# The first sixteen weight chunks in another order, a fourth code slot, the input loaded in eight pieces, and partial products behind the v matmul

**Profiler page.** How to read it: one execution, slowest core, us unless ns; L and a number is a source line. 1 busy time by engine, 2 the same in 40 slices (tenths; PEclk the granted TensorE clock), 3 DMA queues, 4 the chain that set the end, 5 groups by cost and what they waited for, 6 DMA issues and landing times.

```text
span 514.0 us, 7457 instructions
## 1 busy us (share of the span) xinstructions
PE 482.7 (94%) x2248; PEld 391.7 (76%) x2248; DVE 375.4 (73%) x707; ACT 291.0 (57%) x539; POOL 276.3 (54%) x255
## 2 busy tenths in 40 slices
PE   2488989999999999999999999999998999999995
PEld 1246668888888888888888888888886788888884
DVE  6979889847897887997979964884567946466433
ACT  6879868756655775765665733636586512333021
POOL 4786766776655775766665754756299210110001
PEclk9999999999999999999999999999999999999998
DMA  7664532613323332332433201730000000000011
GB/s 213 215 238 133 154 85 84 181 46 102 98 74 97 102 114 92 106 119 83 124 104 94 71 1 53 248 141 1 1 1 0 2 1 22 22 20 22 1 42 41
DMA packets 21415, 43.01 MB, mean 84 GB/s; under 512 B 3328, under 2 KB 3456, under 8 KB 21120
## 3 DMA queue, kind: packets, MB, share of 16 engines
q1 hardware_dynamic: 21152, 42.16, 26.6%
q0 software_dynamic: 224, 0.38, 0.3%
HBM read 40.42 MB, written 2.10 MB: 83 GB/s over the span
## 4 chain that ended last, share of the span: by engine, by line
PE 84%; DVE 4%; issue 4%; ACT 3%; POOL 1%; ACTq 0%; DVEq 0%; POOLq 0%
PE bank L1114 74%; PE bank L1282 2%; PE bank L1127 2%; PE bank L1402 1%; PE bank L1174 1%; ACT prob L1070 1%; PE bank L1136 1%; DVE rmax L1666 0%; ACT pT_hi L887 0%; PE bank L1162 0%; DVE bn L1620 0%; DVE pT_lo L1459 0%; PE bank L1315 0%; ACT eb_hi L887 0%; PE bank L1171 0%
## 5 line engine op out<-in xcount | busy, mean ns | idle before, releaser
L790 POOL TENSOR_TENSOR wf<-value,scale 128x512 f32<-128x512 f32 x50 | 64.6, 1291 | 70.4 <-DVE value L1491 70.1
L1114 PE MATMUL bank<-x_hi,gu_hi 128*128 128x512 f32 x224 | 88.5, 395 | 0.0
L1114 PE MATMUL bank<-x_lo,gu_hi 128*128 128x512 f32 x224 | 87.3, 390 | 0.0
L1114 PE MATMUL bank<-x_hi,gu_lo 128*128 128x512 f32 x224 | 87.3, 390 | 0.0
L870 POOL TENSOR_TENSOR rstd<-veps,neg_half 128x1 f32<-128x1 f32 x24 | 13.2, 550 | 110.8 <-issue 104.6
L895 ACT ACTIVATE bank<-code 128x512 f32<-128x512 int32 x124 | 68.7, 585 | 0.0
L1455 DVE TENSOR_TENSOR xs<-bank,xs 128x512 f32<-128x512 f32 x56 | 38.5, 687 | 23.9 <-PE bank L1114 23.4
L1469 DVE SCALAR_TENSOR_TENSOR low<-bent,bank 128x512 f32<-128x512 f32 x62 | 42.3, 682 | 12.0 <-ACT bank L895 7.4
L1114 PEld LDWEIGHTS bank<-x_hi,gu_lo 128*128 128x128 f32 x224 | 42.1, 188 | 8.8
L1114 PEld LDWEIGHTS bank<-x_lo,gu_hi 128*128 128x128 f32 x224 | 42.1, 188 | 7.9
L1114 PEld LDWEIGHTS bank<-x_hi,gu_hi 128*128 128x128 f32 x224 | 42.1, 188 | 7.9
(11 more groups left out here) (228 smaller groups left out, 1163.7 us busy)
## 6 DMA issues: line engine op xcount, KB each, us to landing
code<-codes SPq DMA_DIRECT2D x62, 256.0 KB, 2.7
scale<-scales SPq DMA_DIRECT2D x100, 128.0 KB, 3.0
xs<-xT SPq DMA_DIRECT2D x2, 1024.0 KB, 7.4
ea_raw<-ex_A SPq DMA_DIRECT2D x1, 2048.0 KB, 9.7
eb_raw<-ex_B SPq DMA_DIRECT2D x1, 2048.0 KB, 8.7
out<-rows SPq DMA_DIRECT2D x8, 256.0 KB, 2.0
bgu_raw<-loB_gu SPq DMA_DIRECT2D x1, 896.0 KB, 5.8
wqkv_raw<-w_qkv SPq DMA_DIRECT2D x1, 768.0 KB, 4.3
```

Of the source, the lines that this page charges most:

```text
L790: pool.tensor_tensor(w, v, scale[:, i % RING_CODES, :], ALU.mult).then_inc(scaled_done, 1)
L1114: last = nc.tensor.matmul(ps, a, b, start=start and i == 0 and n == 0, stop=stop and i == len(terms) - 1 and n == 2)
```

**Timings so far.**

| what | before |
|---|---|
| time, median of 3 runs | 517.43 us (516.74 to 517.47) |
| the profiled execution | 515.85 us, span 514.0 us |
| busy TensorE, VectorE, ScalarE, GpSimd | 482.7, 375.4, 291.0, 276.3 us |
| share of TensorE in the chain that ended last | 84% |
| loads of codes (256 KB each) | 62, 2.7 us from issue to landing (median) |
| loads of x | 2 of 1024 KB, 7.4 us |

**Task.**

```python
def _dequant(codes, scales):
    w = NF4[codes]                                  # table of 16 values
    ...                                             # times scales, by blocks of 64

def _L0_attn_ref(x, ...):
    q, k, v = (lin_lora(x, dequant(codes_attn[i], ...), A[i], B[i]) for i in range(3))
    attn = (q + k + v) / 3.0
    o = lin_lora(attn, dequant(codes_attn[3], ...), A[3], B[3])
    x1 = x + o
    g, u = lin_lora(x1, ...), lin_lora(x1, ...)     # 1792 wide, dequantized too
    d = lin_lora(silu(g) * u, ...)
    return x1 + d
# then: the same kind of weight (ffn), attention, a mixture of 64 small experts
```

**Modification.** The o chunks are mixed with the first q, k and v. In the front the items of a chunk stand in one fixed order, with the items on acc, m1 and o at new places in it: m1 between "mid" and "clip", acc between "low" and "out". The front has four code slots instead of three; x comes in eight loads of 256 KB, each with a semaphore of its own and at a set chunk; the other early loads are set to chunks too, and the two of o's low-rank part go ahead of the others on GpSimd's queue with a semaphore of their own. The last two pieces of x are split behind the front. On TensorE the three partial products of the stage before all stand behind the matmul that adds v.

```diff
-    chunks = [("o", k) for k in range(KT)] + [(m, i) for i in range(KT) for m in "qkv"]
+    chunks = [("o", 0), ("o", 1), ("q", 0), ("o", 2), ("k", 0), ("o", 3), ("v", 0)]
+    chunks += [(m, i) for i in range(1, KT) for m in "qkv"]
...
+FRONT = 4 * KT
+RING_FRONT = 4
 RING_CODES = 3
...
-XSPLIT_AFTER = [6, 7, 8, 9, 11, 12, 13, 14]
+XSPLIT_AFTER = [7, 9, 10, 12, 13, 15]
+EXTRA_LOADS = {6: ["x0"], 8: ["x1"], 9: ["x2"], 11: ["x3"], 12: ["x4"], 13: ["x5", "gate_a"], 14: ["gate_b"],
+               15: ["x6"], 16: ["x7"], 18: ["down"]}
...
     order.append(("low", CHUNKS[0]))
-    for j in range(4 * KT):
-        half(CHUNKS[j], 0)
+    merge_at = {2: 0, 3: 1, 5: 2, 7: 3}
+    for j in range(FRONT):
+        order.append(("mid", CHUNKS[j]))
+        if j in merge_at:
+            order.append(("omerge", merge_at[j]))
+        if j in (10, 13):
+            order.append(("m1", (j - 10) // 3))
+        order += [("clip", CHUNKS[j]), ("low", CHUNKS[j + 1])]
+        if j in merge_at:
+            order.append(("osplit", merge_at[j]))
+        if j in (8, 11, 14):
+            order.append(("acc", (j - 8) // 3))
+        order.append(("out", CHUNKS[j]))
         if j == 3:
             order.append(("eyes", 0))
-        half(CHUNKS[j], 1)
         if j in XSPLIT_AFTER:
             order.append(("xsplit", XSPLIT_AFTER.index(j)))
-    due.clear()
...
-    alone(("g", 0))
-    order.append(("acc", KT - 1))
-    alone(("u", 0), 0)
-    order.append(("bprep", 0))
-    alone(("u", 0), 1)
-    order += [("bprep", 1), ("m1", KT - 1)]
-    alone(("g", 1), 0)
-    order += [("x1", 0), ("x1", 1)]
+    order += [("mid", ("g", 0)), ("m1", KT - 2), ("clip", ("g", 0)), ("low", ("u", 0)), ("out", ("g", 0)), ("xsplit", 6),
+              ("mid", ("u", 0)), ("acc", KT - 1), ("clip", ("u", 0)), ("low", ("g", 1)), ("out", ("u", 0)), ("bprep", 0),
+              ("mid", ("g", 1)), ("clip", ("g", 1)), ("m1", KT - 1), ("bprep", 1), ("xsplit", 7), ("x1", 0), ("x1", 1)]
     alone(("g", 1), 1)
...
+        def code_slot(j):
+            return j % RING_FRONT if j < FRONT else (j - FRONT) % RING_CODES
...
+        def code_before(j):
+            return max(m for m in range(j) if code_slot(m) == code_slot(j))
...
+            for j in range(RING_FRONT):
+                load_code(j)
+                if j >= 2:
+                    load_scale(CHUNKS[j - 2])
+            for j, c in enumerate(CHUNKS):
+                if j < RING_FRONT:
+                    continue
+                for name in EXTRA_LOADS.get(j, []):
+                    load_extra(name)
...
+                sp.wait_ge(mid_done, code_before(j) + 1)
+                sp.wait_ge(top_ready, code_before(j) + 1)
+                load_code(j)
...
-                if i:
-                    pe.wait_ge(m1hi_done, i)
-                    pe.wait_ge(m1lo_done, i)
-                    pe.wait_ge(xhi_done, i)
-                    pe.wait_ge(xlo_done, i)
-                    partial(i - 1, 0)
                 pe.wait_ge(sum_done, i + 1)
                 nc.tensor.matmul(acc_ps[:, :], unit_eye[:, :], wf[:, CHUNKS.index(("k", i)) % RING_W, :],
...
                                  start=False, stop=True).then_inc(acc_ready, 1)
                 if i:
-                    partial(i - 1, 1)
-                    partial(i - 1, 2)
+                    pe.wait_ge(m1hi_done, i)
+                    pe.wait_ge(m1lo_done, i)
+                    pe.wait_ge(xhi_done, i)
+                    pe.wait_ge(xlo_done, i)
+                    for r in range(KT - 1):
+                        partial(i - 1, r)
```

More of the change, by code:

```diff
@@ L196, in alone @@
         due.clear()
-    alone(("g", 0))
-    order.append(("acc", KT - 1))
-    alone(("u", 0), 0)
-    order.append(("bprep", 0))
-    alone(("u", 0), 1)
-    order += [("bprep", 1), ("m1", KT - 1)]
-    alone(("g", 1), 0)
-    order += [("x1", 0), ("x1", 1)]
+    order += [("mid", ("g", 0)), ("m1", KT - 2), ("clip", ("g", 0)), ("low", ("u", 0)), ("out", ("g", 0)), ("xsplit", 6),
+              ("mid", ("u", 0)), ("acc", KT - 1), ("clip", ("u", 0)), ("low", ("g", 1)), ("out", ("u", 0)), ("bprep", 0),
+              ("mid", ("g", 1)), ("clip", ("g", 1)), ("m1", KT - 1), ("bprep", 1), ("xsplit", 7), ("x1", 0), ("x1", 1)]
     alone(("g", 1), 1)
-    order += [("merge", ("g", 0)), ("x1", 2), ("split", ("g", 0)), ("dprep", 0), ("x1", 3), ("merge", ("u", 0))]
+    order += [("merge", ("g", 0)), ("x1", 2), ("split", ("g", 0)), ("dprep", 0), ("x1", 3),
+              ("merge", ("u", 0))]
     alone(("u", 1), 0)
@@ L364, in build @@
         code = at("code", 0, [P, RING_CODES, 512], I32)
+        code_fourth = at("code_fourth", 128, [P, 512], I32)
         scale = at("scale", 6, [P, RING_CODES, 512])
@@ L488, in build @@
         hid_ps = bank[6:8]
-        codes_in = [sem(f"codes_in{i}") for i in range(RING_CODES)]
+        codes_in = [sem(f"codes_in{i}") for i in range(RING_FRONT)]
         scale_in = [sem(f"scale_in{i}") for i in range(RING_CODES)]
         sqkv_in = sem("sqkv_in")
-        x_in = sem("x_in")
+        x_in = [sem(f"x_in{n}") for n in range(NB * KT)]
         eye_in = sem("eye_in")
+        olora_in = sem("olora_in")
         lora_in = sem("lora_in")
+        rows_in = sem("rows_in")
         lorad_in = sem("lorad_in")
@@ L608, in build, with code_uses, code_at @@
         LAST = ("mix", TT - 1)
+        def code_slot(j):
+            return j % RING_FRONT if j < FRONT else (j - FRONT) % RING_CODES
+        def code_uses(j):
+            return sum(code_slot(m) == code_slot(j) for m in range(j + 1))
+        def code_before(j):
+            return max(m for m in range(j) if code_slot(m) == code_slot(j))
+        def code_at(j):
+            return code_fourth[:, :] if code_slot(j) == RING_CODES else code[:, code_slot(j), :]
         def split_no(c):
@@ L704, in _, with load_code, load_scale @@
         def _(sp):
[L706 to L712, removed]
+            def load_code(j):
+                sp.dma_start(code_at(j), codes[j]).then_inc(codes_in[code_slot(j)], 16)
+            def load_scale(c):
+                i = SCALED.index(c)
+                if i >= RING_CODES:
+                    sp.wait_ge(scaled_done, CHUNKS.index(SCALED[i - RING_CODES]) + 1)
+                src = scales[i].unsqueeze(1).to_broadcast([2, QB, 512])
+                for g in range(2):
+                    sp.dma_start(scale[g * QB:(g + 1) * QB, i % RING_CODES, :],
+                                 src[g]).then_inc(scale_in[i % RING_CODES], 16)
@@ new lines, in load_extra @@
+            def load_extra(name):
+                if name[0] == "x":
+                    n = int(name[1:])
+                    b, k = n // KT, n % KT
+                    sp.dma_start(xs[:, b, k, :], xT[:, k, b * SEQ:(b + 1) * SEQ]).then_inc(x_in[n], 16)
+                elif name == "gate_a":
+                    sp.dma_start(low_rows[:, 1:6], stack_low).then_inc(rows_in, 16)
+                    sp.dma_start(agu_raw[:, :, :], loA_gu).then_inc(agu_in, 16)
+                elif name == "gate_b":
@@ L713, in _ @@
                     sp.dma_start(bgu_raw[:, :], loB_gu).then_inc(bgu_in, 16)
[L714 to L717, removed]
+                else:
                     sp.dma_start(la_d[:, :], loA_d).then_inc(lorad_in, 16)
                     sp.dma_start(lb_d[:, :, :], loB_d).then_inc(lorad_in, 16)
-                    sp.dma_start(low_rows[:, 1:6], stack_low).then_inc(lorad_in, 16)
+            for j in range(RING_FRONT):
+                load_code(j)
+                if j >= 2:
+                    load_scale(CHUNKS[j - 2])
@@ L724, in _ @@
                     sp.dma_start(lb_f[:, :], loB_f).then_inc(loraf_in, 16)
[L725 to L737, removed]
+                sp.wait_ge(mid_done, code_before(j) + 1)
+                sp.wait_ge(top_ready, code_before(j) + 1)
+                load_code(j)
+                if j == 5:
+                    load_scale(("o", 2))
+                elif j == 6:
+                    load_scale(("o", 3))
+                elif j >= FRONT:
+                    load_scale(c)
             sp.wait_ge(unit_ready, 2 * NF)
@@ L762, in _ @@
         def _(pool):
+            pool.dma_start(la_o[:, :], loA_o).then_inc(olora_in, 16)
+            pool.dma_start(lb_o[:, :], loB_o).then_inc(olora_in, 16)
             pool.dma_start(sc_qkv[:, :, :], scales_qkv).then_inc(sqkv_in, 16)
             pool.dma_start(ident[:, :], eye).then_inc(eye_in, 16)
-            pool.dma_start(la_o[:, :], loA_o).then_inc(lora_in, 16)
-            pool.dma_start(lb_o[:, :], loB_o).then_inc(lora_in, 16)
             pool.dma_start(la_qkv[:, :], loA_qkv).then_inc(lora_in, 16)
@@ L799, in _ @@
                         pool.wait_ge(scaled_done, j + 1)
-                        pool.tensor_tensor(w, w, wf[:, (j - 1) % RING_W, :], ALU.add).then_inc(sum_done, 1)
+                        pool.tensor_tensor(w, w, wf[:, CHUNKS.index(("q", c[1])) % RING_W, :], ALU.add).then_inc(sum_done, 1)
                 elif kind == "xsplit":
```

(20 more changed lines are left out.)

**Forecast.** TensorE was taken as busy from about 70 us, the front ahead of it as paced by VectorE. Some 3.5 to 4 us of gaps and 0.9 us in the last stage summed to about 4.5 us: 513.0 us, between 510.5 and 516.2.

**After the run.** Change in run time: -0.38%.

| what | before | changed |
|---|---|---|
| time, median of 5 runs | 517.12 us (516.50 to 517.47) | 515.07 us (514.04 to 515.29) |
| ratio, 95% interval | | 0.9962, 0.9948 to 0.9975 |
| profiled execution, span | 515.85 us, 514.0 us | 515.06 us, 513.3 us |
| busy TensorE, VectorE, ScalarE, GpSimd | 482.7, 375.4, 291.0, 276.3 us | 482.9, 375.2, 291.2, 276.5 us |

What follows compares the result with a forecast made beforehand.

Steps and rivals of the forecast that it cites:

- the gain that was forecast: Front, ahead of TensorE's stretch from about 70 us: gaps closed and last stage shortened, about 4.5 us in sum.
- o's low-rank product: VectorE in the front: its 0.63 us wait for this product goes, as the product's loads are now first.
- the late code load: VectorE's 1.29 us wait, from ScalarE's 2.04 us wait behind a megabyte of x; fourth slot and split x close it.
- The step on the partial product: Last stage: the 0.93 us partial product ahead of k and v moves into the wait for acc's split, 0.9 us gained.
- The step that failed: VectorE up to the last v chunk: of 7.5 us of gaps, some 3.5 to 4 us are taken off.
- The statement that the wait for m1 would mostly stay: VectorE's 1.55 us wait mostly stays: low-clock product still takes 5.08 us, and as many operations stand between.
- The low clock of the first product: TensorE's first m1 product: still at the low clock, still taking its 5.08 us.
- The rival named in the prediction: TensorE's high clock a stage later: product 5.08 instead of 2.98 us, some 6 us lost, 519.0 us; slower given 0.08.

**Why the prediction was right in its direction and wrong in its size.**

**The main cause.** The change brings the decoding of the first v chunk forward by 2.06 us, and the new order of VectorE and ScalarE gives most of it back at the next step: in it the split of acc (q + k + v) stands behind the clip of its chunk and the first step of the next one, and the first product of m1 starts only 0.56 us earlier. With that one item put back ahead of clip in the first three stages, and all else of the change kept, the kernel took 511.70 us, a ratio of 0.9905 to the kernel before against 0.9960 and 0.9962 of the change as it was made. That is 4.8 us faster than before, about the gain that was forecast; the place of one item kept about half of it back. (Some 0.4 us between these two kernels lies in the first product, which took 5.04 us with the item put back and 5.46 as the change was made; that may be chance.)

The timelines of ScalarE and TensorE in the changed kernel show how:

```profile
28.92 0.61 ACT L940 ACTIVATE bent<-code 128x512 f32<-128x512 int32 x1
29.44 0.58 ACT L940 ACTIVATE bank<-code 128x512 f32<-128x512 int32 x1
29.96 0.57 ACT L932 ACTIVATE wq_hi<-bank 128x512 fp32r<-128x512 f32 x1
```

```profile
26.77 2.07 PE L1215 MATMUL bank<-wf,unit_eye 128*128 128x512 f32 x2 [2.23 <-POOL wf L840]
```

The v matmul is over at 28.84 us. ScalarE, which makes the high half of acc, takes its items in the order of the list and is still at a "mid" when the bank is ready and then does the two operations of "low"; it reaches `wq_hi` at 29.96, 1.1 us after the bank was ready. VectorE's half follows at 31.02 us, behind its own clip and low. In the kernel before, ScalarE waited for that bank and copied it at once; with acc ahead of clip it copied it at 28.90 us.

**What was right.** The two waits that the change was to close are closed: o's low-rank product (0.63 us) and the late code load (1.29 us) no longer hold VectorE up. The step on the partial product was right too in its size: forecast 0.9 us in the last stage (from the third m1 to the fourth), measured 0.8 (7.99 against 8.81 us, and 8.82 with that part alone undone). What it left out is that this did not pay on its own: with the partial products moved in the kernel before and nothing else changed, the time was 516.69 against 516.43 us. In that run's trace GpSimd splits a piece of x between k and v, the v matmul waits 1.04 us for it, TensorE's granted clock falls to 0.50, the low level, and a stage stretches to 10.70 us; what each of the two costs was not separated.

**The step that failed.** The prediction took 3.5 to 4 us of VectorE's gaps up to the last v chunk as gained, as if VectorE set the pace and a closed gap stayed closed. It did not follow the path from the first v chunk to acc. On VectorE eight operations stand between the two in the new order and five stood there before: the merge of the last o chunk, a clip and a "low" came in, and the path took 6.11 us instead of 4.60. Behind it a loop sets the pace: m1 of one stage, some items of ScalarE and VectorE, acc of the next stage, a product on TensorE, the next m1. A gap that is closed ahead of m1 opens again at m1, where it grew from 1.55 to 2.83 us. Over the same 63 steps the gaps went from 6.9 to 6.6 us, and the last v chunk was decoded 0.95 us earlier. With acc ahead of clip they are 3.7 us and it is decoded 3.85 us earlier, which is what the prediction took for granted. In the loop the new order gave with one hand and took with the other: from m1 to acc 4.57 us instead of 4.20, from acc to m1 4.72 instead of 5.08, together 9.28 us before and 9.29 after. With acc ahead of clip the first part is 3.17 us and the loop 8.76 and 8.57.

The second wait also shows what a gap's length is worth. In the kernel with only the partial products moved, one execution had the code in time and the first v chunk 1.43 us earlier than the kernel before (25.54 against 26.97 us), yet acc came only 0.27 us earlier (31.30 against 31.57), since GpSimd was still at a split of o's weights.

The Trainium skill, "Perfetto Trace Analysis", section "Optimization Strategy", says to find the gaps on the most contended engine, then what blocks it, and to make those dependencies start sooner or finish faster. This case's trace bears out the second half: closing gaps of VectorE that were not the loop's left the stages at 9.29 us, and making acc start sooner brought them to 8.76 and 8.57.

**The statement that the wait for m1 would mostly stay** was wrong: it grew by 1.28 us at the first m1. The prediction had as many operations between acc and m1 as before, but VectorE has six there in the new order instead of seven (0.60 us), the product and the two small matmuls behind it took 0.5 us longer, and the rest is small gaps that closed.

**The low clock of the first product** was expected to stay and did: its matmuls come 0.43 us apart at first, 0.23 us at the high level, and the product took 5.46 us in the changed kernel against 5.08 before. The rival named in the prediction, a high clock that comes a whole stage later, did not happen. With 13 matmuls added ahead, whose output nothing reads, the product took 2.8 us and the kernel 513.25 us. So the second part of what was lost at the first m1 lies there: the product began 0.56 us earlier and ran 0.4 us longer, as the clock rose at 37.1 us or later against 36.8 before. The length of this product varies: 5.08 and 4.78 us in the two traces of the kernel before.

**What stays open.** The last m1 comes 0.84 us earlier in the two first traces and 1.35 us between the two later ones, while the medians differ by 2.05 and 2.07 us. So the traces account for about half of the measured gain, most of it the 0.8 us of the last stage, and the rest is no success of the forecast sum. The executions of the kernel before spread from 513.80 to 518.37 us (23 runs), those of the changed one on the same chip from 513.58 to 514.74 (12 runs), and those of the kernel before with the partial products alone from 514.22 to 517.58 us. The old chunk order is thus the less steady one. Two things go with this. In three traces with the old order the first v chunk is decoded at 25.54, 26.97 and 27.46 us, in five with the new one between 24.74 and 25.11. And of the 41 executions of the kernel before that ran beside the experiments, the 11 with a mean granted clock of 0.999 or 1.000 took 513.77 to 516.24 us and the seven with 0.992 to 0.994 took 516.34 to 518.76, while no execution of the changed kernel has less than 0.997. But both traces of the kernel before are of executions below its median, and where the clock fell in a long one was not seen.

**What to carry to other kernels.**

Before the gaps of a busy engine are added up as gain, follow one round from a late result to the next result of its kind, and count only what that round waits for; if the round keeps its length, gaps move and nothing is won. Where several engines walk through one list in order, the place of the item that feeds the product can matter more than earlier loads (here 2.7 to 3.4 us against the 2.05 us of the whole change): ask at which moment its input is ready, and what stands ahead of it on each engine that handles it. Changes that look independent can hang together: moving the partial products shortened the last stage by 0.8 us with the new chunk order and brought nothing in the time without it.

**What the runs showed of the hardware.**

The first long product ran at the low level of TensorE's clock (1.2 of 2.4 GHz, by matmuls 0.43 us apart instead of 0.23) although the view of busy times gives a granted clock of 1.00 for that stretch (32 to 37 us of the changed kernel); the spacing of the matmuls had to be read. It rose 4.4 us after the start of the product in the kernel before, at about 36.8 us, and 5.3 us after it or later in the changed one, at 37.1 to 37.6 us. After added work that went on from 22.65 us with little pause, it was up by about 28.5 us (the two v matmuls at 26.97 us took 1.73 us instead of 2.07, the eight added ones behind them 2.48 us in all) and stayed up over the 1.50 us of waiting before the product. With the partial products alone moved it fell once in the front: after two matmuls of 1.13 us and 1.04 us of waiting, the v matmuls took 2.03 us, and the granted clock reads 0.77, 0.50 and 0.88 in the stretches from 48 to 54 us; in the changed kernel it stayed up over waits of 0.98 and 1.01 us. The Trainium skill, "TensorE: Matmul & The Clock Gate", section "What's actually happening", says that the low clock is the default and activity releases it, and that the moment of the rise varies; the traces agree, with 4.36 to 5.26 us from the start of the first product to that of the operation behind it in the seven traces without added matmuls, where TensorE had been idle for 1.5 to 3.0 us before it, and 2.82 us behind the added ones.
